# Attention: value products turned round, rows overlapped, and reciprocals of the sums spread through HBM

### What does this kernel compute?

```python
q = concat([q_nope, rope(q_pe)]); k = concat([k_nope, rope(k_rope)])
scores = einsum('bqhd,bkhd->bhqk', q, k) * scale
probs = softmax(where(causal, scores, -inf))
out = einsum('bhqk,bkhv->bqhv', probs, v).reshape(b, s, H * VDIM) @ wo.T
```

### Which lines change?

Value products: `vin` becomes the stationary operand and the turned tiles of a head stream, up to 512 columns, into `psO` with the value channels of two heads on the partitions. All of a pair are made in two steps, 11 and 12 steps after the pair's first. The turned tiles lie by key block in place of three buffers. The result has the layout of `oT`, so `turn_out`, its copy by ScalarE and the tile `o` go. The division needs each query's reciprocal along the free axis on 64 partitions per head: the SyncE queue writes the 128 x 8 reciprocals to HBM as four-byte elements, waits for that, and reads them back with two broadcasting DMAs. VectorE multiplies 5 steps after the reciprocal.

Rows: the values, division and output product of a row's last pairs are made in the first steps of the next row, the output product in steps 7 to 10. The first row is written out, the loop has two iterations, and the last row and a tail of 12 steps are written out. `q` and `PR` have a buffer more.

```diff
+    APPLY, BROADCAST, OUTPUT = 11, 13, 7
+    TAIL = OUTPUT + CH + 1
+    KEYROW = 3 * 128
-        q, qsw = sb("at_q", [128, T]), sb("at_qsw", [128, T])
+        q, qsw = [sb(f"at_q{i}", [128, T]) for i in range(2)], sb("at_qsw", [128, T])
-        PR = [sb(f"at_P{i}", [128, T]) for i in range(3)]
-        PT = [sb(f"at_PT{i}", [128, T]) for i in range(3)]
+        PR = [sb(f"at_P{i}", [128, T]) for i in range(4)]
+        TURNED = (KEYROW + 128) * CH - 128
+        PT = [m.x[:, CH:, :].rearrange("p t d -> p (t d)")[:, 0:TURNED], wq.rearrange("p h x -> p (h x)")[:, 0:TURNED]]
-        o = sb("at_o", [128, CH, 2, KVR])
+        rcT = [sb(f"at_rcT{i}", [128, T]) for i in range(2)]
+        rows_of_pair = nc.dram_tensor("at_rc_rows", (2, 2, CH, 128), F32).ap()
...
+            def spread(b, pr, first):
+                k = b * APAIRS + pr
+                sp.wait_ge(s.at_rc, k + 1)
+                sp.dma_start(rows_of_pair[pr % 2].rearrange("h i q -> q h i"), rc[:, pr % 2, :, :], allow_slow_non_contiguous=True).then_inc(s.at_rc_rows, 16)
+                sp.wait_ge(s.at_rc_rows, 16 * (k + 1))
+                if not first:
+                    sp.wait_ge(s.at_oT, k - 1)
+                for hh in range(2):
+                    sp.dma_start(rcT[pr % 2][hh * KVR:(hh + 1) * KVR, :],
+                                 rows_of_pair[pr % 2, hh].rearrange("i q -> (i q)").partition_broadcast(KVR)).then_inc(s.at_rcT, 16)
...
+        def rows(eng, begin, step):
+            begin()
+            for n in range(UNITS):
+                step(0, n, True, False, True)
+            with eng.Fori(1, B - 1) as b:
+                for n in range(UNITS):
+                    step(b, n, True, True, True)
+            for n in range(UNITS):
+                step(B - 1, n, True, True, False)
+            for n in range(TAIL):
+                step(B, n, False, True, False)
...
-            def values(b, n):
-                evacuated(b, n)
-                if n % 8 == 0 and n:
-                    pe.wait_ge(s.at_o, b * APAIRS + n // 8)
-                i = n % CH
-                at = n % 8 * KVR
-                for j in range(i + 1):
-                    mm = pe.matmul(psO[:, at:at + KVR], PT[n % 3][:, j * 128:(j + 1) * 128], vin[:, j, :],
-                                   start=(j == 0), stop=(j == i))
-                mm.then_inc(s.at_pv, 1)
+            def values(b, pr, keys, prior):
+                if keys[0] == 0:
+                    evacuated(b, 8 * pr + 6)
+                    evacuated(b, 8 * pr + 7)
...
+                for j in keys:
+                    for hh in range(2):
+                        mm = pe.matmul(psO[hh * KVR:(hh + 1) * KVR, j * 128:T], vin[:, j, :], turned_keys(PT[hh], j),
+                                       start=(j == 0), stop=(j == CH - 1))
+                    mm.then_inc(s.at_pv, 1)
...
+            def step(b, n, made, prior, more):
+                g = due(n, APPLY, made, prior)
+                if g is not None and g % 8 == 0:
+                    values(b, g // 8, (0, 1), prior)
+                g = due(n, APPLY + 1, made, prior)
+                if g is not None and g % 8 == 0:
+                    values(b, g // 8, (2, 3), prior)
+                if made and n % CH == CH - 1 and (more or n // CH + 2 < AH):
+                    queries(b, n // CH + 2, first=not prior and n // CH + 2 < 6)
+                if made:
+                    scores(b, n, prior)
+                g = due(n, 2, made, prior)
+                if g is not None:
+                    turn(b, g, prior)
+                if prior and OUTPUT <= n < OUTPUT + CH:
+                    output(b, n - OUTPUT, made)
...
-                if turned_out is not None:
-                    act.wait_ge(s.at_oT_ready, b * APAIRS + turned_out + 1)
-                    act.activation(oT[:, turned_out, :], psQ[1][:, :], ACT.Copy).then_inc(s.at_oT, 1)
...
+                    if n % CH == 0 and (more or n // CH < AH - 1):
+                        rope(b, n // CH + 1, prior)
...
+                g = due(n, 9, made, prior)
+                if g is not None and g % 8 == 0:
+                    pr = g // 8
+                    dve.wait_ge(s.at_exp, b * UNITS + g + 8)
+                    dve.reciprocal(rc[:, pr % 2, :, :], sm[:, pr % 2, :, :]).then_inc(s.at_rc, 1)
+                g = due(n, BROADCAST + 1, made, prior)
+                if g is not None and g % 8 == 0:
+                    pr = g // 8
+                    dve.wait_ge(s.at_rcT, 32 * (b * APAIRS + pr + 1))
+                    dve.wait_ge(s.at_pv, (b * APAIRS + pr + 1) * CH)
+                    dve.tensor_tensor(oT[:, pr % APAIRS, :], psO[:, :], rcT[pr % 2][:, :], ALU.mult).then_inc(s.at_oT, 1)
```

More of the change, by code:

```diff
@@ L1513, in attention, with last_in_bank, due, turned_rows @@
         psO = ctx.enter_context(nc.psum_tensor("at_O", [128, 512], F32))
-        s = sems(nc, ctx, "at_loaded", "at_w_ready0", "at_w_ready1", "at_w_done0", "at_w_done1", "at_w_hi", "at_w_split", "at_in",
+        s = sems(nc, ctx, "at_loaded", "at_w_ready0", "at_w_ready1", "at_w_done0", "at_w_done1", "at_w_hi", "at_w_split",
+                 "at_qin", "at_kin0", "at_kin1", "at_vin",
                  "at_g1", "at_q_ready", "at_cos", "at_sin", "at_qsum", "at_q_hi", "at_qT", "at_s_ready",
-                 "at_nm", "at_exp", "at_turned", "at_evA", "at_evD", "at_pv", "at_rc", "at_o",
-                 "at_oT_ready", "at_oT", "at_out_ready", "at_sg", "at_fin", "at_stored")
+                 "at_nm", "at_exp", "at_turned", "at_evA", "at_evD", "at_pv", "at_rc", "at_rc_rows", "at_rcT",
+                 "at_oT", "at_out_ready", "at_sg", "at_fin", "at_stored")
         block = ctx.enter_context(nc.Block())
         LOADS = 6
[L1521 to L1534, removed]
+        BANK = [n % 3 for n in range(UNITS - 1)] + [1]
+        def last_in_bank(n):
+            return next(k for k in range(n - 1, n - 6, -1) if BANK[k % UNITS] == BANK[n])
+        def due(n, late, made, prior):
+            g = n - late
+            return g if (made if g >= 0 else prior) else None
         def of_pair(t, n):
             return t[:, n // 8 % 2, n // 4 % 2, n % 4:n % 4 + 1]
+        def turned_rows(t, i):
+            return t[:, 128 * i:128 * i + KEYROW * (i + 1)].rearrange("p (j x) -> p j x", x=KEYROW)[:, :, 0:128]
+        def turned_keys(t, j):
+            return t[:, KEYROW * j + 128 * j:KEYROW * j + 128 * CH]
         @block.sync
@@ L1549, in _, with store, queries @@
             out = io.out.rearrange("b (c p) d -> b p c d", p=128)
-            for b in range(B):
-                sp.wait_ge(s.at_fin, b + 1)
-                sp.dma_start(out[b], m.acc[:, b * CH:(b + 1) * CH, :]).then_inc(s.at_stored, 16)
-            sp.wait_ge(s.at_stored, 16 * B)
+            def spread(b, pr, first):
[8 more added lines that the diff above has]
+                                 rows_of_pair[pr % 2, hh].rearrange("i q -> (i q)").partition_broadcast(KVR)).then_inc(s.at_rcT, 16)
+            def store(b):
+                sp.wait_ge(s.at_fin, b)
+                sp.dma_start(out[b - 1], m.acc[:, (b - 1) * CH:b * CH, :]).then_inc(s.at_stored, 16)
+            for b in range(B):
+                for pr in range(APAIRS):
+                    spread(b, pr, b == 0 and pr < 2)
+                    if b and pr == 0:
+                        store(b)
+            store(B)
+            sp.wait_ge(s.at_stored, 16 * B)
+        def rows(eng, begin, step):
[9 more added lines that the diff above has]
+                step(B, n, False, True, False)
         @block.tensor
         def _(pe):
-            def queries(b, h):
+            def queries(b, h, first=False):
+                if h % AH == 0:
+                    pe.wait_ge(s.at_qin, (b + h // AH) * 2 + 2)
                 wait(pe, s.at_cos, b * AH + h)
-                mm = split_matmul(pe, psQ[0][:, :], [w[:, h, :] for w in wq2], [x[:, :] for x in qin])
+                mm = split_matmul(pe, psQ[0][:, :], [w[:, h % AH, :] for w in wq2], [x[:, :] for x in qin])
                 mm.then_inc(s.at_q_ready, 1)
@@ L1564, in queries, with scores @@
                     wait(pe, s.at_sin, b * APAIRS + pr)
-                    if pr >= 3:
-                        pe.wait_ge(s.at_oT, b * APAIRS + pr - 2)
-                    mm = split_matmul(pe, psQ[1][:, :], [w[:, pr, :] for w in wqs2], [x[:, :] for x in qin])
+                    if h == 4 and not first:
+                        pe.wait_ge(s.at_sg, 2 * b)
+                    mm = split_matmul(pe, psQ[1][:, :], [w[:, pr % APAIRS, :] for w in wqs2], [x[:, :] for x in qin])
                     mm.then_inc(s.at_q_ready, 1)
-            def scores(b, n):
+            def scores(b, n, prior):
                 h, i = n // CH, n % CH
@@ L1573, in scores @@
                     pe.wait_ge(s.at_qT, b * AH + h + 1)
-                if n >= 3:
-                    pe.wait_ge(s.at_exp, b * UNITS + n - 2)
+                if n == 0:
+                    pe.wait_ge(s.at_kin0, 2 * b + 2)
```

(212 more changed lines are left out.)

76 lines of the change are left out of this document (15 added, 61 removed).

### What did one profiled run look like?

One profiled execution on the slowest core, in us unless ns is written; L12 is line 12 of the kernel. 1 busy time (PEld: TensorE's weight loads), 2 busy tenths in 40 slices (PEclk: granted clock), 3 DMA queues, 4 the chain that ended last, 5 costly groups with the idle time before them and its releaser, 6 DMA issues. The chain is left out here.

```text
span 2194.4 us, 33003 instructions
## 1 busy us (share of the span) xinstructions
PE 1990.5 (91%) x12136; PEld 1706.9 (78%) x12136; DVE 1501.2 (68%) x2213; ACT 1036.9 (47%) x1667; POOL 651.7 (30%) x541
## 2 busy tenths in 40 slices
PE   6989998999998998999999988488879989999998
PEld 5767887887887887887878878366767878878787
DVE  5657878978877888798797783477754535445453
ACT  2445555645555555465466451111115636446353
POOL 3013333323333333343234234100003313233231
PEclk9789999999999999999999998699989989999999
DMA  4001111111111111111101112300010000000000
GB/s 150 1 25 44 30 42 42 30 49 44 28 40 44 30 49 44 30 39 44 42 27 44 34 29 70 128 1 1 0 34 1 1 11 1 1 11 1 10 1 10
DMA packets 89670, 69.42 MB, mean 32 GB/s; under 512 B 5376, under 2 KB 86432, under 8 KB 89248
## 3 DMA queue, kind: packets, MB, share of 16 engines
q1 hardware_dynamic: 89536, 67.43, 10.6%
HBM read 65.06 MB, written 2.36 MB: 31 GB/s over the span
## 5 line engine op out<-in xcount | busy, mean ns | idle before, releaser
L800 DVE SCALAR_TENSOR_TENSOR conv<-piece,w,conv 128x1022 f32<-128x1022 f32 (+2 forms) x480 | 613.4, 1278 | 63.4 <-ACT conv L715 49.1
L77 PE MATMUL piece<-xnT_hi,w_hi 128*128 128x512 f32 x768 | 326.5, 425 | 4.5 <-DVE conv L800 4.1
L79 PE MATMUL piece<-xnT_hi,w_lo 128*128 128x512 f32 x768 | 308.6, 402 | 0.0
L78 PE MATMUL piece<-xnT_lo,w_hi 128*128 128x512 f32 x768 | 307.6, 400 | 0.0
L960 POOL TENSOR_TENSOR rs<-rs,minus_half 128x8 f32<-128x8 f32 x64 | 105.1, 1642 | 586.3 <-DVE rs L876 586.3
L715 ACT ACTIVATE conv<-piece,w 128x1024 f32<-128x1024 f32 x160 | 177.4, 1109 | 179.7 <-PE piece L79 179.5
L1758 DVE TENSOR_REDUCE at_nm<-at_S 128x1 f32<-128x128 f32 (+3 forms) x256 | 124.7, 489 | 193.9 <-PE at_S L1579 191.0
L1705 ACT ACTIVATE at_P<-at_S,at_nm 128x128 f32<-128x128 f32 (+3 forms) x256 | 134.8, 527 | 203.5 <-DVE at_nm L1758 202.6
L726 ACT ACTIVATE conv<-conv 128x1024 f32<-128x1024 f32 x160 | 168.6, 1054 | 38.7 <-DVE conv L800 38.0
L1829 POOL TENSOR_TENSOR at_q<-at_q,at_qsw 64x512 f32<-64x512 f32 x64 | 81.5, 1273 | 354.3 <-DVE at_qsw L1738 253.0
L1603 PE MATMUL at_O<-at_vin,at_PT 128*128 128x64 f32 x1280 | 172.6, 266 | 5.3 <-DVE at_o L1769 5.3
(11 more groups left out here) (248 smaller groups left out, 4030.3 us busy)
## 6 DMA issues: line engine op xcount, KB each, us to landing
L<-cs_rows SPq DMA_DIRECT2D x64, 512.0 KB, 5.1
w<-in_w_pack SPq DMA_DIRECT2D x16, 778.0 KB, 4.4
conv<-in_x SPq DMA_DIRECT2D x8, 512.0 KB, 7.0
conv<-in_d_w SPq DMA_DIRECT2D x2, 1024.0 KB
wo<-in_w_out SPq DMA_DIRECT2D x8, 256.0 KB, 4.7
mi_ew<-in_expert_w SPq DMA_DIRECT2D x1, 2048.0 KB
conv<-in_woT SPq DMA_DIRECT2D x1, 2048.0 KB, 16.1
out<-acc SPq DMA_DIRECT2D x4, 512.0 KB, 3.1
```

The lines of the kernel that those rows point to most:

```text
L77: pe.matmul(out, w[0], x[0], start=first, stop=False)
L78: pe.matmul(out, w[0], x[1], start=False, stop=False)
L79: return pe.matmul(out, w[1], x[0], start=False, stop=last)
L800: dve.scalar_tensor_tensor(dst, piece[slot][:, :, 0:T - k], tap_w(u, ch, TAPS - 1 - k), dst, ALU.mult, ALU.add)\
```

### What were the times without the change?

| what | value |
|---|---|
| median of 3 runs | 2200.8 us |
| the profiled execution: time, span | 2196.35 us, 2194.4 us |
| busy over the span: PE, DVE, ACT, POOL | 91%, 68%, 47%, 30% |
| granted clock over the span | 0.956 |
| PE busy, clock 1700 to 1750 us (inside a row) | 49.26 of 50 us, 1.00 |
| PE busy, clock 1750 to 1800 us (end of the first row) | 42.57 of 50 us, 0.86 |
| output product, 32 of a row's 64 instructions | 6.98 us at full clock |
| idle of PE ahead of the second and third row, "issue" | 4.04 us, 3.81 us |
| first scores of the attention | 1654.2 us |
| last output product ends, last addition, store issued | 2189.1, 2189.86, 2191.11 us |

### Did it help?

The kernel now needs 2.7% more time.

The changed kernel takes 2258.3 us (median of 4 runs, 2248.8 to 2264.5) against 2198.8 us of the kernel before in the same comparison (2193.6 to 2200.9). The ratio is 1.0271, with a 95% interval of 1.0229 to 1.0313: slower, by about 60 us.

A forecast was written before the change was run, and what follows sets the result against it. The prediction took TensorE to set the pace within a row. Pair content -23, boundaries -27, waits +50 and tail +6 us summed to +6, 2207 us; it predicted 2206 us, range 2165 to 2262.

The forecast's parts named there:

- the round trip of the reciprocals: Before VectorE's division: the DMAs have the 10 us of five steps; two in series, about 9 us, counted only in the tail.
- an excess of up to 1.4 us: Any DMA time beyond the five steps, up to 1.4 us, falls into TensorE's wait for the next even head's query.
- The value products: Attention times values on TensorE keeps its price: about 4.2 us a pair before, 4.3 us for 5,120 streamed columns after.
- the two heads' products of 64 output columns run side by side: One of two ways to faster (faster in all 0.38); with 0.5 us of wait per pair it ends at 2175 us.
- The wait for the next head's query: TensorE arrives after about 3.8 us, the rotated query after 5.15: about 1.4 us wait per pair, 28 times, 39 us.
- The values' wait for the last turned tile: Before the lumped value products TensorE waits for the last turned tile, about 0.35 us x 32 = 11 us.
- The pair as a whole: TensorE's content of a pair falls from 13.91 us between pairs to 13.2 us: 32 x -0.71 = -23 us.
- Boundaries: Idle time and half clock between rows: 34 us saved less 7 for the one backward jump that stays, -27 us.
- The tail: End of the span: +6 us, from two DMAs in series before the last division, about 9 us, partly covered.
- The half clock: On the far side, the waits pull the granted clock to half as at the row boundaries, up to 2270 us.

### Why the direction was right and the main cause was not the one named

The forecast was 2206 us within 2165 to 2262, slower with a chance of 0.53; measured were 2258.3 us against 2198.8. The range held it near its upper end. The direction came out as forecast by luck: two terms of the sum were wrong and pull opposite ways. With the value products at the size that they turned out to have, and all else as forecast, the sum would have been 2207 - 59 = 2148 us, so faster. The kernel is slower because of a wait that the forecast put at nothing.

**The main cause: the round trip of the reciprocals, +88 us.** The forecast gave the two transfers about 9 us, for which it named no row, against 10 us of five steps, and said that an excess of up to 1.4 us would fall into a wait that TensorE had anyway. This is the step that failed. In a pair inside the first row the transfers need 8.3 us from the write to the issue of the read, and 4.9 us from there to the multiplication, 13.2 together. Over all 32 pairs the SyncE queue waited 283.5 us for the write, 8.9 each. The five steps last 9.35 us where nothing waits for the transfers (with the write in longer runs, from 1728.99 to 1738.34 us). The excess did not fall into TensorE's wait either, which is for the next head's query and sums to 45.0 us with the transfers and to 44.9 without them. VectorE, which works in order, waits in front of the multiplication, 82.2 us in 27 waits, and with it wait the maxima, the exponentials, the turning of the tiles and so the sums of the next pair: a loop of 15.7 us.

Three kernels, each the changed one with a single thing different, show it. With the transfers removed (a constant in place of the reciprocals) the kernel took 2170.4 us. With the write alone changed, from 1024 elements of four bytes to 128 runs of 32 bytes, the read could be issued 1.44 us after the write, and the kernel took 2170.4 us again. With all the small elements kept and nobody waiting for what they deliver it took 2171.7. So the 88 us come from waiting for the write in small elements, and not from its traffic nor from the series of two transfers. The longer runs deliver the reciprocals in another order than the products need; a form that has both was not tried.

The Trainium skill, "DMA: Bandwidth & Descriptors", section "Rules for kernel authors", says that a transfer whose last dimension is strided is broken up into one descriptor for each element, and advises to make it contiguous. The trace agrees: 1040 packets, under 512 bytes all of them, for the 4 KB of one write, against 144 with the runs of 32 bytes. But the packets themselves do not fill the 8.3 us. In the changed kernel's trace they all lie between 1742.9 and 1743.7 us, and the waiting queue is released at 1750.29; in the next pair they lie before 1759.8, and the release is at 1766.48. With the longer runs the packets end by 1730.3 and the release comes at 1730.65. So the small elements delay the release by more than 6 us after the last recorded packet; what fills that time no run shows.

**The value products: 2.5 us a pair, where 4.3 were forecast.** The forecast multiplied 5,120 streamed columns by the pace of the output product. It named the case that the two heads' products of 64 output columns run side by side as a way to a faster kernel, and this is what they do. Their starts are 0.01 to 0.04 us apart, and the two steps take 1.65 and 0.80 us at full clock. That is worth 1.85 us a pair, or 59 us over 32 pairs if all of it counted. By this estimate the kernel with the write in longer runs, 30 us faster than the kernel before, would without it be some 30 us slower; no run forced the products one behind the other, so the 59 us are not shown. The Trainium skill, "TensorEngine Tiling (Array Packing)", section "Key Properties", says that different tiles of the array can load weights and multiply in parallel; the paired starts agree.

**The wait for the next head's query: right in size.** The forecast was that the chain of the query's rotation through VectorE, GpSimd and ScalarE would stay at 5.15 us, that TensorE would reach its reader in 3.8, and so wait 1.4 us once a pair. Measured are 5.18 us for the chain, and a wait of 1.41 us with the transfers and 1.42 without. Taking this wait away gave no time back: with the rotation one step earlier the changed kernel took 2270.2 us in place of 2258.3, and without transfers a single execution took 2190.1 in place of 2170.4. In the latter TensorE waits 0.6 to 1.1 us for ScalarE's copies in place of the query.

**The values' wait for the last turned tile: about right.** Forecast was 0.35 us; with the write in longer runs TensorE goes to them about 0.3 us after its last turning.

**The pair as a whole.** The forecast had 13.2 us of content for TensorE, and with the waits 13.2 + 1.4 + 0.35 = 14.95 us. Its own terms give 13.4 for the content: 13.91, less 0.44 and 0.19 for the turning out and its wait, plus 0.1 for the values. That slip is 0.2 us a pair, about 6 us in all. With 13.4, the two waits, and 2.45 us for the values in place of 4.3, a pair comes to 13.3, and 13.3 was measured once the transfers were out of the way. The transfers add 2.3 to 3.4 us to the first six pairs of the first row.

**Boundaries and tail.** Forecast was 27 us less at the row boundaries. With the write in longer runs the three distances from row to row are 119.6, 126.1 and 127.4 us, where they were 138.2, 136.7 and 131.1. Less eight pairs each, of 13.3 and of 13.91 us, that leaves 54 us against 72: 18 less. The tail was forecast at +6 us; from the last reciprocal to the end it is 24.3 us before, 35.1 as changed and 27.5 with the write in longer runs: +11, and +3 once the write is quick.

**The half clock.** It was named as the far side, up to 2270 us, and is a part of the outcome, but as a consequence: the granted clock from 1655 to 2140 us is 0.90 as changed, and 0.97 with the same kernel writing in longer runs, whose waits of 1.42 us per pair leave it at 1.00 inside a row (1700 to 1750 us). Where the transfers add a wait of 2.23 us, the products behind it run at half clock (512 columns 0.91 us apart, against 0.45). How much of the 88 us is the clock and how much the waits themselves was not separated.

### What carries over to other kernels?

A transfer on the path is to be priced by its pieces and not by its bytes alone: 4 KB in four-byte pieces took 8.3 us, longer than the 4.4 us of the read that filled 256 KB behind it. Before a transfer is given a fixed number of steps, the pieces of each leg are to be counted. Turning the layout on a side that keeps the runs of the write long is the way that the runs point to; a form that also delivers the reciprocals in the order that the products need was not tried. An engine that works in order and waits at a fixed step passes a late transfer on to all that is due behind it, so the lateness comes back in each round of the loop, not once; and a spare wait elsewhere absorbs it only if what ends that wait does not itself hang on the blocked engine (here the query is rotated by VectorE, and TensorE's wait for it stayed at 45 us).

### What did the runs show of the hardware?

- Writing 1024 four-byte elements from 128 partitions to HBM took 8.2 to 10.6 us from the issue to the release of the waiting queue, over the 32 writes of one trace; the same 4 KB in 128 runs of 32 bytes took 1.44 us in 29 of 32 and 3.2 at most. In all eight writes of four-byte elements in the first row the last packet was recorded within 2.1 us of the issue.
- Two products with 64 stationary columns each, into the two halves of the output partitions, start 0.01 to 0.04 us apart, here with 32-bit floats: 2 x 1,792 columns, for which the output product's pace of 0.218 us for 256 gives 3.05 us as an estimate, went in 1.65 us. The order in the program (alternating, or two of one head and then two of the other) made no difference.
- VectorE's subtraction of two operands in SBUF, 128 x 512, that splits keys and queries, took 692 ns before and about 1640 ns after the change. Before, GpSimd was idle at that time (1762 to 1765 us); after, its sum runs beside it: in the trace of the changed kernel VectorE's starts at 1786.31 and takes 1.65 us, GpSimd's at 1786.02 takes 1.39. It is about 0.95 us, three times in each of three rows. With the rotation one step earlier the same subtraction takes 0.69 us again: it starts at 1935.97, after GpSimd's sum (1934.37, 1.28 us) has ended. There it is the instruction of VectorE ahead of the subtraction, on the same keys, that runs beside the sum and takes 1.53 us (1934.40), against 0.42 before the change. So the longer time goes with what runs beside GpSimd's sum, and moves with it; no run was made for this alone.
